# Joining the k and v projections of two neighbouring groups, and laying attention probabilities in two tiles by turns

## What was changed

The k weights of groups g and g+1 (g even) stand side by side as one matrix of 256 columns, and so do the v weights. Slots of even groups (they "lead") make k and v for both groups; the odd group's k is normalised there into a tile of its own, and v of both is copied from a new bank fill, ("Z", n). Slots of odd groups project only q, qx, kx and vx. The weight fills are spread anew over the slots; raw k and v weights have their own tile and are loaded once per pair. Laid probabilities alternate between two tiles, so that a laying waits for the moves of two items earlier. Tiles are placed anew in memory.

```diff
-W_FILLS = 6
+OWN_FILLS, PAIR_FILLS = (0, 1, 4), (2, 3)
-KIND_ORDER = (0, 2, 3, 1)
+KIND_ORDER = (0, 2, 1, 3)
-HEAD_SLOTS.update({g: tuple(B * (g - 1) + 1 + w // 2 for w in range(6)) for g in range(4, G)})
...
+for g in range(4, G, 2):
+    n = B * g
+    W_PLAN.update({n: [(g, 6), (g, 7)], n + 1: [(g + 1, 0)], n + 2: [(g + 1, 1)], n + 3: [(g + 1, 4)],
+                   n + 4: [(g + 1, 6), (g + 1, 7)]})
+    if g + 2 < G:
+        W_PLAN.update({n + 5: [(g + 2, 2), (g + 2, 3)], n + 6: [(g + 2, 0), (g + 2, 1)], n + 7: [(g + 2, 4)]})
...
+def head_fills(g):
+    return OWN_FILLS + (PAIR_FILLS if g % 2 == 0 else ())
...
+        if o.leads:
+            f.plan(5, ("Z", o.n))
-    for (g, w), bank in zip(o.weights, (6, 7, 6) if o.n == 0 else W_BANKS):
+    for (g, w), bank in zip(o.weights, (7, 6) if o.n == 1 else (6, 7) if o.projects and o.leads else W_BANKS):
...
+        def laid_of(item):
+            return c.probs_laid[1] if item >= 2 and item % 2 == 0 else c.probs_laid[0]
+
+        def head_weights(w, g):
+            pair = w in PAIR_FILLS
+            hi, lo = (c.kv_hi, c.kv_lo) if pair else (c.w_hi[g % 2], c.w_lo[g % 2])
+            at = w % 2 * W_WIDTH
+            return hi, lo, slice(at, at + W_WIDTH)
...
 def project_item(o, t):
+                    def pair_values():
+                        name = ("Z", o.n)
+                        bank = fills.bank(name) if t else fills.claim(pe, name)
+                        last = product(bank, t * W_WIDTH, 3)
+                        if t:
+                            fills.filled(last, name)
...
-                    product(bank, 0, 0)
-                    product(bank, 256, 2)
-                    fills.filled(product(bank, 384, 3), name)
+                    last = product(bank, 0, 0)
+                    if o.leads:
+                        last = product(bank, W_WIDTH, 2)
+                    fills.filled(last, name)
+                    if o.leads and t == 1:
+                        pair_values()
...
+                    if o.leads and t == 0:
+                        pair_values()
...
 def take_projection(o, t):
+                    bank, last = square_heads(0, 3, 4 if o.leads else 2)
+                    last.then_inc(proj_read, 1)
+                    if o.leads and t == 1:
+                        name = ("Z", o.n)
+                        bank = fills.wait_full(act, name)
+                        fills.drain(act.activation(c.values[:, o.s].rearrange("p t g n -> p (t g n)"), c.ps[:, bank, :],
+                                                   ACT.Copy), name)
+                    bank, last = square_heads(1, 0, 3)
+                    act.activation(c.values_x[:, o.n % 4, t, :], c.ps[:, bank, 3 * HD:4 * HD], ACT.Copy).then_inc(proj_read, 1)
...
 def normalise_item(o, tiles=(0, 1)):
+                        name, count = ("proj", o.n, 2 * t), 3 if o.leads else 2
+                        ins = scaled(c.heads[:, o.par, t, 0:count, :], name, 0, 3, count)
+                        if o.leads:
+                            ins = scaled(c.keys_b[:, o.s, t:t + 1, :], name, 3, 6, 1)
+                        fills.drain(ins, name)
...
 def lay_item_probs(o, side):
-                    before = o.n - 3
-                    if side == 0 and before >= 0:
-                        v.wait_ge(probs_moved[before % 2], (before // 2 + 1) * (16 * MOVES))
+                    item = o.n - 2
+                    if side == 0 and item == 2:
+                        v.wait_ge(split_kind, 2 * len(KINDS))
+                    if side == 0 and item not in (0, 2):
+                        last_user = 0 if item == 1 else item - 2
+                        v.wait_ge(probs_moved[last_user % 2], (last_user // 2 + 1) * (16 * MOVES))
```

More of the change, by code:

```diff
@@ L186, with slot_of @@
 FIRST_SLOT = {g: ITEM_ORDER.index((g, 0)) for g in range(G)}
-HEAD_SLOTS = {1: (0, 0, 0, 1, 1, 1), 2: (6, 6, 6, 7, 7, 7), 3: (9, 9, 11, 11, 8, 8)}
-HEAD_SLOTS.update({g: tuple(B * (g - 1) + 1 + w // 2 for w in range(6)) for g in range(4, G)})
[L189 to L197, removed]
+W_PLAN = {0: [(1, 0)], 1: [(1, 1), (1, 4)], 2: [(0, 6), (0, 7)], 3: [(1, 6), (1, 7)],
+          6: [(2, 2), (2, 3), (2, 0)], 7: [(2, 1), (2, 4)], 8: [(3, 0)], 9: [(3, 1)], 10: [(2, 6), (2, 7)],
+          11: [(3, 4)], 12: [(3, 6), (3, 7)], 13: [(4, 2), (4, 3)], 14: [(4, 0), (4, 1)], 15: [(4, 4)]}
+for g in range(4, G, 2):
[4 more added lines that the diff above has]
+        W_PLAN.update({n + 5: [(g + 2, 2), (g + 2, 3)], n + 6: [(g + 2, 0), (g + 2, 1)], n + 7: [(g + 2, 4)]})
+HI_ORDER = [(0, w) for w in range(4)] + [at for n in sorted(W_PLAN) for at in W_PLAN[n] if at[1] != 4]
+def head_fills(g):
+    return OWN_FILLS + (PAIR_FILLS if g % 2 == 0 else ())
+def slot_of(g, w):
+    return next(n for n in W_PLAN if (g, w) in W_PLAN[n])
 class Slot:
@@ L213, in __init__ @@
             self.g, self.s = ITEM_ORDER[n]
+            self.leads = self.g % 2 == 0
+            self.lead = ITEM_ORDER.index((self.g - self.g % 2, self.s))
         if self.averages:
@@ L243, in plan_slot @@
         f.plan(4, ("Yc", 1, 0))
-        f.plan(5, ("Yc", 1, 1))
-    if o.scores:
+        f.plan(7, ("Yc", 1, 1))
+    if o.n == 1:
+        for j, bank in enumerate((4, 6, 7)):
+            f.plan(bank, ("slot", o.n, HEADS_T + j))
+    elif o.scores:
         fill(*range(HEADS_T, HEADS_T + 3))
@@ L253, in plan_slot @@
         fill(*range(SCORES, SCORES + 4))
-W_COLS = {0: (0, 256), 1: (256, 256), 2: (512, 128), 3: (640, 128)}
-CENTRED = (0, 1, 2, 4)
+W_WIDTH = 2 * P
+CENTRED = (0, 1, 2)
 def plan_mixed(f):
@@ L419, in front_stage @@
         raw_loaded, late_loaded, hi_ready = st.sem("raw_loaded"), st.sem("late_loaded"), st.sem("hi_ready")
-        raw_p_loaded = st.sem("raw_p_loaded")
+        raw_p_loaded, raw_kv_loaded = st.sem("raw_p_loaded"), st.sem("raw_kv_loaded")
         proj_read, rstd_ready, negated = st.sem("proj_read"), st.sem("rstd_ready"), st.sem("negated")
@@ L454, in front_stage @@
         wq = [a[f"L1_xattn_{n}"].rearrange("(g r p) i -> g p r i", r=HPG, p=P) for n in ("wq", "wqx")]
-        wkv = [a[f"L1_xattn_{n}"].rearrange("(g p) i -> g p i", p=P) for n in ("wk", "wv")]
+        wkv = [a[f"L1_xattn_{n}"].rearrange("(g r p) i -> g p r i", r=2, p=P) for n in ("wk", "wv")]
         wkvx = a["L1_xattn_w_kv_x"].rearrange("(s g p) i -> s g p i", s=2, p=P)
         wproj = a["L1_xattn_wproj"].rearrange("(o p) (s g n) -> o g p s n", p=P, s=2, g=G)
-        LOADS, P_LOADS = 6, 2
+        LOADS, KV_LOADS, P_LOADS = 4, 2, 2
         late = [(c.w_router, a["L1_ffn_w_router"].rearrange("(k p) n -> p k n", p=P)),
@@ L532, in load_heads, with load_pair @@
                     for n in range(2):
-                        sp.dma_start(c.raw_w[:, 4 + n, :], wkv[n][g]).then_inc(raw_loaded, 16)
-                        sp.dma_start(c.raw_w[:, 6 + n, :], wkvx[n][g]).then_inc(raw_loaded, 16)
+                        sp.dma_start(c.raw_w[:, 4 + n, :], wkvx[n][g]).then_inc(raw_loaded, 16)
+                def load_pair(g):
+                    for n in range(2):
+                        sp.dma_start(c.raw_kv[:, 2 * n:2 * n + 2, :], wkv[n][g // 2]).then_inc(raw_kv_loaded, 16)
                 def load_out(g):
@@ L548, in move_item_probs @@
                             sp.dma_start(c.probsT[item % 2][32 * j:32 * j + 32, :, i, :],
-                                         c.probs_laid[32 * i:32 * i + 32, :, j, :]).then_inc(probs_moved[item % 2], 16)
+                                         laid_of(item)[32 * i:32 * i + 32, :, j, :]).then_inc(probs_moved[item % 2], 16)
                 fills.wait_full(sp, ("gate", 0, 0))
                 load_heads(0)
-                load_out(0)
-                for w in range(W_FILLS):
+                load_pair(0)
+                for w in PAIR_FILLS:
+                    fills.wait_full(sp, ("W", 0, w))
+                load_pair(2)
+                for w in OWN_FILLS:
                     fills.wait_full(sp, ("W", 0, w))
                 load_heads(1)
+                fills.wait_full(sp, ("proj", 0, 0))
+                load_out(0)
                 for o in SLOTS:
@@ L559, in _ @@
                         fills.wait_full(sp, ("W", g, w))
-                    for g in range(1, G - 1):
-                        if o.n == max(HEAD_SLOTS[g]):
+                        if w == OWN_FILLS[-1] and g + 1 < G:
                             load_heads(g + 1)
-                    for g in range(G - 1):
-                        if o.n == OUT_SLOTS[g]:
+                        if w == PAIR_FILLS[-1] and g + 2 < G:
+                            load_pair(g + 2)
+                        if w == 7 and g + 1 < G:
                             load_out(g + 1)
@@ L575, in _ @@
                 sp.wait_ge(raw_loaded, 16 * LOADS * G)
+                sp.wait_ge(raw_kv_loaded, 16 * KV_LOADS * (G // 2))
                 sp.wait_ge(late_loaded, 16 * len(late))
@@ L794, in turn_weight @@
                     if w < 6:
```

(108 more changed lines are left out.)

11 lines of the change are left out of this document (5 added, 6 removed).

## The computation

```python
ln_out = _ln(hidden_states, ln_w, ln_b)
q = _ln(_fp8_linear_pertensor(ln_out, wq, ...).reshape(b, s, g, hpg, d), qln_w, qln_b)
k = _ln(_fp8_linear_pertensor(ln_out, wk, ...).reshape(b, s, g, d), kln_w, kln_b)
v = _fp8_linear_pertensor(ln_out, wv, ...).reshape(b, s, g, d)
core = _gqa(q, k, v)                       # softmax(q k' / sqrt(d)) v, per group
qx = _ln(_fp8_linear_pertensor(ln_out, wqx, ...).reshape(b, s, g, hpg, d), qxln_w, qxln_b)
kx, vx = jnp.split(jnp.einsum('bsi,oi->bso', cond, w_kv_x), 2, axis=-1)
xout = _gqa(qx, _ln(kx, kxln_w, kxln_b), vx)
catq = _div_clamp_fp8(jnp.concatenate([core, xout], axis=-1), proj_smooth)
return jnp.einsum('bsi,oi->bso', catq, wproj) * (proj_in_scale * proj_w_scale)
```

## The kernel as it stood

| | before |
|---|---|
| median of 3 runs | 985.63 us (985.36 to 986.09) |
| profiled execution: time, span | 990.28 us, 988.5 us |
| TensorE matmul busy | 909.2 us (92%) |
| VectorE busy | 707.4 us (72%) |
| ScalarE busy | 573.4 us (58%) |
| GpSimd busy | 135.3 us (14%) |
| busy in the 50 us from 600: TensorE, VectorE, ScalarE | 49.74, 41.93, 38.09 us |

### Profiler output for the unedited kernel

One profiled execution on the slowest core, in us unless ns is written; L12 is line 12 of the kernel. 1 busy time (PEld: TensorE's weight loads), 2 busy tenths in 40 slices (PEclk: granted clock), 3 DMA queues, 4 the chain that ended last, 5 costly groups with the idle time before them and its releaser, 6 DMA issues.

```text
span 988.5 us, 15876 instructions
## 1 busy us (share of the span) xinstructions
PE 909.2 (92%) x5254; PEld 681.3 (69%) x5254; DVE 707.4 (72%) x1541; ACT 573.4 (58%) x2117; POOL 135.3 (14%) x186
## 2 busy tenths in 40 slices
PE   5989999999968789999999999999999997789796
PEld 3647566656657667878787887878787876555453
DVE  3673554656796897878888778888888888665653
ACT  4451335556556866778677776768687766331310
POOL 2001201100002121211112121211112121000000
PEclk9998999999999999999999999999999999789898
DMA  7001000000101213323331422423322622110000
GB/s 219 1 1 63 1 1 1 2 1 1 44 1 43 81 49 76 96 71 81 99 94 48 117 73 68 125 63 87 102 71 56 201 57 73 43 43 0 22 0 22
DMA packets 64083, 56.80 MB, mean 57 GB/s; under 512 B 11201, under 2 KB 62978, under 8 KB 64002
## 3 DMA queue, kind: packets, MB, share of 16 engines
q1 hardware_dynamic: 63904, 55.76, 20.9%
q10 hardware_dynamic: 98, 0.03, 0.0%
HBM read 21.15 MB, written 1.05 MB: 22 GB/s over the span
## 4 chain that ended last, share of the span: by engine, by line
PE 48%; DVE 23%; SPq 17%; issue 4%; DMA 4%; ACT 3%; POOL 1%; DVEq 0%
SPq L548 17%; PE ps L959 5%; DVE laid L1687 5%; PE ps L876 5%; PE ps L835 4%; PE ps L889 4%; DMA group_probsT<-laid 4%; DVE group_probs L1681 3%; PE ps L904 3%; PE ps L692 2%; PE ps L682 2%; PE ps L705 2%; PE ps L670 2%; PE ps L850 2%; PE ps L744 2%
## 5 line engine op out<-in xcount | busy, mean ns | idle before, releaser
L1261 ACT ACTIVATE group_probs<-ps,score_bias 128x256 f32<-128x256 f32 x256 | 117.4, 484 | 53.3 <-DVE score_bias L1670 53.3
L835 PE MATMUL ps<-group_w_hi,xq 128*128 128x256 f32 (+1 forms) x512 | 133.1, 301 | 5.5 <-DVE group_heads L1656 3.8
L1670 DVE TENSOR_REDUCE score_bias<-ps 128x2 f32<-128x512 f32 x128 | 87.7, 691 | 57.3 <-PE ps L889 57.3
L876 PE MATMUL ps<-group_probsT,group_values 128*128 128x512 f32 x256 | 120.7, 607 | 5.7 <-DVE x_all L1694 3.5
L835 PE MATMUL ps<-group_w_lo,xq 128*128 128x256 f32 (+1 forms) x512 | 122.9, 282 | 0.0
L889 PE MATMUL ps<-group_kT,group_qT 128*128 128x256 f32 x512 | 116.0, 379 | 0.1
L1218 ACT ACTIVATE group_squares<-ps 128x128 f32<-128x128 f32 x384 | 109.7, 347 | 10.7 <-PE ps L835 9.2
L889 PEld LDWEIGHTS ps<-group_kT,group_qT 128*128 128x128 f32 x512 | 97.0, 190 | 26.6 <-issue 10.8
L835 PEld LDWEIGHTS ps<-group_w_hi,xq 128*128 128x128 f32 x512 | 99.9, 195 | 7.3 <-DVE group_heads L1656 4.2
L835 PEld LDWEIGHTS ps<-group_w_lo,xq 128*128 128x128 f32 x512 | 99.9, 195 | 1.0
L1218 ACT ACTIVATION_READ_ACCUMULATOR group_squares<-ps 128x1 f32 x384 | 99.0, 280 | 0.0
(11 more groups left out here) (258 smaller groups left out, 1762.4 us busy)
## 6 DMA issues: line engine op xcount, KB each, us to landing
group_probsT<-laid SPq DMA_DIRECT2D x512, 64.0 KB, 2.0
group_raw_p<-in_L_xattn_wproj_dram SPq DMA_DIRECT2D x16, 256.0 KB, 3.4
group_raw_w<-in_L_xattn_wq_dram SPq DMA_DIRECT2D x8, 256.0 KB, 2.9
group_raw_w<-in_L_xattn_wqx_dram SPq DMA_DIRECT2D x8, 256.0 KB, 3.1
group_raw_w<-in_L_xattn_w_kv_x_dram SPq DMA_DIRECT2D x16, 128.0 KB, 3.2
x_all<-in_x_dram SPq DMA_DIRECT2D x2, 512.0 KB, 6.4
front_work<-in_ctx_dram SPq DMA_DIRECT2D x1, 1024.0 KB, 6.7
group_raw_w<-in_L_xattn_wk_dram SPq DMA_DIRECT2D x8, 128.0 KB, 3.0
```

The source lines that it names most:

```text
L835: last = pe.matmul(c.ps[:, bank, at:at + width], x_, w[:, k, col:col + width], start=k == 0 and m == 0, stop=k == KD - 1 and m == 1)
L876: last = pe.matmul(c.ps[:, bank, :].rearrange("p (i n) -> p i n", i=BLOCKS), c.values[:, item % 4, kt, side, :], c.probsT[item % 2][:, kt, ...
L1261: last = act.activation(c.probs[:, side, h, t, :], c.ps[:, fills.bank(name), t * S:(t + 1) * S], ACT.Exp, bias=c.score_bias[:, i:i + 1], a ...
L1670: v.tensor_reduce(c.score_bias[:, i:i + 2], c.ps[:, bank, :].rearrange("p (t n) -> p t n", n=S), AX.X, ALU.max, negate=True).then_inc(nega ...
```

## Forecast, written ahead of the run

The prediction took TensorE to bound the long middle stage, with a loop through VectorE nearly as long. Savings of 3 to 4 us for each eight slots, 12 to 16 us over four rounds, led to 972 us, range 960 to 979.

## On the chip

Run time went down by 1.5%.

| | before | after |
|---|---|---|
| median | 985.86 us (4 runs, 985.36 to 989.57) | 972.28 us (4 runs, 968.39 to 975.84) |
| ratio after/before | | 0.9846 (95% interval 0.9810 to 0.9881) |
| profiled execution: time, span | 990.28 us, 988.5 us | 975.84 us, 974.1 us |
| TensorE matmul busy | 909.2 us | 887.3 us |
| VectorE busy | 707.4 us | 707.1 us |

What follows compares the result with a forecast made beforehand.

Steps and rivals of the forecast that it cites:

- TensorE's saving would not arrive in full: Odd-group slots: dropped k and v matmuls save 1.84 us in 16 of 32 slots, 29 us, not all expected.
- Fill-free odd slots: The one odd-group slot in four without two weight fills comes down to about 15.2 us, by VectorE's loop.
- What the moves cost: First laying transpose: laying tiles by turns remove its 0.37 us wait on the moves, more where it is longer.
- TensorE busy without a gap: Long middle stage: TensorE is never idle, and a slot lasts 16.50 us from one item's scores to the next's.
- 3 to 4 us for each eight slots: Middle stage: the estimated saving of the whole change in each round of eight slots.
- 12 to 16 us over four rounds: Middle stage: the estimated total saving, from 3 to 4 us in each of four rounds of eight slots.
- Even-group slots stalling, the way to be slower: Sixteen even slots, with seven squares per tile and a joint value bank, stall over 1 us each: about 989 us; slower 0.06.

## Afterwards

### Why the prediction was right, and which of its terms were mis-sized

The forecast was 972 us with a range of 960 to 979, and 972.28 us was measured. That the median came within 0.3 us is luck, since the four runs spread over 7.5 us. What bounds the slots after the change was forecast rightly; what the moves had cost before it was not.

The main cause of the gain: in the middle stage three loops of nearly equal length run side by side, through TensorE's own work, through the moves of the laid probabilities, and through VectorE up to the residual add. The second laying tile takes the loop through the moves away, and the joint products shorten TensorE's in slots of odd groups. What is gained is the distance down to the loop that is then the longest: TensorE's in slots of even groups (67.4 us for four slots), VectorE's in slots of odd groups (65.3 us). In the profiled executions slots 2 to 31 (a slot's time runs from the end of one item's last maximum to that of the next) fell from 512.76 to 498.79 us, 13.97 of the 14.4 us between the two spans. Neither part alone gives this. The second laying tile alone made the kernel 0.75% faster (ratio 0.9925, 0.9896 to 0.9955), the joint products alone nothing that can be measured (0.9988, 0.9958 to 1.0017), both together 1.54%. The joint products came with a new spread of the weight fills over the slots and new places of tiles; no run tells these apart from them.

**TensorE's saving would not arrive in full: right, and shown.** The step was that dropping sixteen matmuls from each odd-group item is worth 1.84 us of TensorE in 16 slots, 29 us in all, but that VectorE's loop (maxima, both layings, the weight fills for a coming group, and the residual add that frees a PSUM bank) stops it at about 16.6 us in slots with two fills and 15.2 us without. Measured were 16.50, 16.75, 16.75 and 15.32 us in the four slots of an odd group. Against the kernel with only the second tile, where TensorE is the bound, the four odd slots fell from 67.33 to 65.32 us: 2.0 us of the 7.4 us that 4 times 1.84 us would be. Taking the second laying out of that loop, by doing the residual add ahead of it, shortened the four odd slots by a further 2.3 us with no work removed, to 965.14 us in all. So the order of VectorE's work was the bound there, and not its amount or TensorE.

**Fill-free odd slots: right in size, by another link.** About 15.2 us was forecast by the loop through the residual add. The chain after shows slots 29 to 31 of 15.34, 15.33 and 15.33 us bound by the quantised averages, for which the output product waits:

```profile
807.95 1.24 DVE group_cat L116
...
809.23 2.18 PE ps L958 x16
...
812.80 3.83 PE ps L930 x8
816.63 1.74 PE ps L943 x8
```

This is why moving the add ahead of the second laying shortened such slots by little: slots 30 and 31 fell from 15.33 to 15.16 and 15.17 us, their chain still runs through the quantised averages (L116), and the average (L930) fell from 3.83 to 3.67 us. Slot 29 took 15.59 us: there the average waited 0.50 us for the last move of the laid probabilities, so the next loop is already close.

**What the moves cost: mis-sized.** The forecast called TensorE busy without a gap in the middle stage, and booked the second laying tile as the removal of a wait of 0.37 us, "and more where it is longer". That wait was read in one slot, in a stretch (595 to 699 us) where the chain ran through TensorE. Earlier in the same stage the chain before ran through the moves, item after item:

```profile
467.49 1.25 DVE laid L1687
...
471.18 1.26 DVE laid L1687
...
482.61 0.60 SPq L548
...
483.25 2.02 DMA group_probsT<-laid
...
485.37 1.25 DVE laid L1687
```

One tile made a loop of its own: lay, issue 16 moves, most of them 0.64 us apart, wait 2.0 us for the last to land, lay again. It took 17.88 us here (467.49 to 485.37) and 17.36 us on average over the seven items up to the laying at 589.01, where a slot with the second tile alone, bound by TensorE, takes 16.83 us. The first laying of an item waited 1.0 us for the moves on average there (0.28 to 1.88 us), not 0.37 us. Nor was TensorE busy without a gap: in the 50 us from 450, 500 and 550 us it was busy for 48.76, 49.54 and 48.73 us, with the second tile alone for 49.74 us in each. Between 700 and 770 us the two loops were nearly level: slots 24 to 27 took 67.51 us, and 67.33 us with the second tile alone.

Over slots 2 to 31 the second tile alone saves 7.15 us of the 13.97 us that the change saves, about half; one tile under the joint products takes all of it back (513.65 us against 512.76 us before). The Trainium skill, "DMA: Bandwidth & Descriptors", section "Anatomy of one DMA — SWDGE (gpsimd) path", puts the fixed part of a transfer at about 2.0 us, most of it the confirmation of the write. The landing of 2.02 us here agrees, and so does the median of 2.0 us of all moves of the kernel before, though these moves go through SyncE's queue; single ones took longer, 3.14 us before the laying at 589.01.

The error in this term did little to the sum, because another was somewhat too large. The forecast doesn't say how its 3 to 4 us for each eight slots add up. Its odd slots, three of 16.6 us and one of 15.2 us against 67.3 us for four slots bound by TensorE (measured with the second tile alone), give about 2.3 us, which leaves 0.7 to 1.7 us for the tiles. Measured for each eight slots from 8 to 31 were 1.5 to 2.4 us from the second tile, and 1.7 to 1.9 us more from the joint products on top of it. So that 12 to 16 us over four rounds stood against 14.0 us measured in the slots is in part two errors that offset each other. The account would have failed on a change with only one of the two parts: joint products alone would have been forecast some us faster, and they gained nothing that can be measured.

**Even-group slots stalling, the way to be slower: did not come.** The forecast named a stall of over 1 us in each such slot as the way to be slower. In the changed kernel they take 67.4 us by fours, as with the second tile alone (67.3 us). Sixteen products of 256 columns in a half slot take 1.91 us where eight of 256 and eight of 128 took 1.84 us, and in the slots with output fills the turned heads wait some 0.1 us for a bank (L917 1.44 us against 1.31). The copy out of the joint value bank is nowhere on the chain of these slots.

### What to carry to other kernels

Where several engines go round a pipeline slot in nearly the same time, write down each loop (work plus every wait back to itself) and take the largest in each kind of slot; removing work from one loop is worth only the distance to the next. A buffer that is refilled after a DMA makes such a loop, and a short wait at it in one slot, where TensorE is the bound, doesn't say what it costs in other slots: read it in every slot. When the chain then runs through the order of instructions on one engine, look first for the small instruction that releases a bank and stands behind a long one: moving one add ahead of a laying was worth 6.0 us in slots 2 to 31 here.

### What the runs showed of the hardware

Making a product narrower than 256 columns bought almost nothing here: most 128-column products issued 0.11 us apart (the second of a row of eight 0.05 to 0.06 us after the first) and 256-column ones 0.11 to 0.12 us, each with a weight load of its own, at a granted clock of 1.00 (2.4 GHz).

The spread of the runs, 0.8%, goes with the granted clock. The four runs of the changed kernel took 975.84, 972.78, 971.78 and 968.39 us at mean granted clocks of 0.967, 0.971, 0.971 and 0.976. The busy time by stretch shows where, first in the profiled execution of the changed kernel:

```profile
50.00:100.00 50.00, 47.16 (x170) 30.91 (x169) 26.54 (x61) 17.84 (x33) 3.97 (x6) 0.93 0.08 27
```

and in that of the kernel with the add first (the third number from the end is the clock):

```profile
50.00:100.00 50.00, 47.16 (x182) 30.52 (x181) 28.46 (x65) 19.41 (x35) 3.97 (x6) 1.00 0.09 27
```

TensorE was busy for 47.16 us of these 50 us in both, and for 38.66 and 38.56 us of the 50 us before, so no row here tells what made the clock differ. It was 1.00 in one and 0.93 in the other, and with a further 0.97 against 1.00 between 150 and 200 us the pipeline of slots began 5.6 us later in the first. What set this is open. It is why slots are compared here by their lengths and not by when they end.
